# A recurrence cut into pieces: the test of agreement moved to step 98 of a piece

### What does this kernel compute?

```python
h = tokens(x, W, b, cls)                       # [2, 3137, 128]
h = concatenate([h, txt], axis=1)              # [2, 3649, 128]
h = h + lstms(layernorm(h))
h = h + mixture(layernorm(h))
...
def step(carry, inp):                          # one LSTM step, keras order of gates
    h, c = carry
    z = z_in + h @ U
    i, f, g, o = split(z, 4)
    c_new = sigmoid(f) * c + sigmoid(i) * tanh(g)
    h_new = sigmoid(o) * tanh(c_new)           # a masked step keeps h and c
...
x = lstm_layer(inputs, mask, W0, U0, b0)       # 256 units: X and Y, 128 each
latent = lstm_layer(x, mask, W1, U1, b1)       # 128 units: Z
```

### What was edited?

The state is kept and compared at step MEET = 98 of a piece. The second pass ends there, with 98 steps instead of 115, and saves its state as `mid` without a shift. The loop body goes on from it: steps 98 to 114, the shift by one piece, steps 0 to 97, and then the comparison with `mid`. The columns of the last piece are left out of the comparison, as no piece follows it. The first pass starts at step 21 instead of 25, and Z starts at step 66 instead of 75 of the second pass. The shift inside the body is made in two parts, of X and Y while Z does its last step, and of Z behind that; the comparison at the end of the body is split in the same way. The projections of the first X and Y step of a stretch are issued at the stretch's start and no longer at the end of the pass before it.

```diff
-WARM = ((25, NEVER, NEVER), (0, 9, 75))
+WARM = ((21, NEVER, NEVER), (0, 9, 66))
+TOKENS = 1 + (224 // PATCH) ** 2 + 512
+MEET = 98
...
-        def iterations(a, az):
-
-            for it in range(a, L + (az < L)):
-                yield (it if it < L else None), (it - 1 if it > az else None)
+            return sum(has_low(i, exact) for i in range(a, j + 1)) if j >= a else 0
+
+        def iterations(a, b, az):
+
+            for it in range(a, b + 1):
+                yield (it if it < b else None), (it - 1 if it > az else None)
+
+        def stretches(again):
+
+            if not again:
+                _, exact, az = WARM[1]
+                return ((0, MEET, exact, az, 0),)
...
+            return ((MEET, L, 0, MEET, 0), (0, MEET, 0, 0, L - MEET))
...
-            def one_pass(plain, a, exact, az, next_a, last=False):
+            def stretch(plain, a, b, exact, az, done):
                 def wait(sem, n):
                     if n > 0:
                         pe.wait_ge(sem, n)
 
-                for j, t in iterations(a, az):
+                for c in (X, Y):
+                    project(c, a, plain)
+                if done:
+                    pe.wait_ge(begun_done, 2)
+                for j, t in iterations(a, b, az):
...
+                        if done and t == a:
+                            pe.wait_ge(begun_done, 4)
...
-            nc.vector.memset(begun[:, :, :], 0.0)
+            nc.vector.tensor_copy(ends[:, 0:NC - NB], first[:, NB:])
+            nc.vector.tensor_copy(ends[:, NC - NB:], first[:, 0:NB])
...
+                def compare(group, n):
+
+                    for c in group:
+                        dve.wait_ge(full_ready[c], low_count(c, b - 1))
+                        dve.wait_ge(cell_ready[c], count(c, b - 1))
+                    for kind in range(2):
+                        cut = slice(3 * kind + group[0], 3 * kind + group[-1] + 1)
+                        nc.vector.tensor_tensor(near[:, cut, :], state[:, cut, :], mid[:, cut, :], ALU.subtract)\
+                            .then_inc(diff_done, 1)
+                    dve.wait_ge(diff_done, n + 2)
+                    for kind in range(2):
+                        cut = slice(3 * kind + group[0], 3 * kind + group[-1] + 1)
+                        nc.vector.copy_predicated(near[:, cut, :], wide(ends[:, :]).to_broadcast([P, len(group), NC]),
+                                                  wide(zeros[:, :]).to_broadcast([P, len(group), NC])).then_inc(zero_done, 1)
+                    dve.wait_ge(zero_done, 2 + n + 2)
+                    for kind in range(2):
+                        cut = slice(3 * kind + group[0], 3 * kind + group[-1] + 1)
+                        ins = nc.vector.tensor_tensor(near[:, cut, :], near[:, cut, :], near[:, cut, :], ALU.mult)
+                    ins.then_inc(shift_done, 1)
...
+                def follow(group, n):
+
+                    for c in group:
+                        dve.wait_ge(low_ready[c], low_count(c, b - 1))
+                        dve.wait_ge(cell_ready[c], count(c, b - 1))
+                    at, size = (0, 2 * k) if len(group) == 2 else (2 * k, k)
+                    moved = shifted[:, at:at + size, :]
+                    by_kind = moved.rearrange("p (k c) n -> p k c n", k=k)
+                    now = state[:, 0:3 * k, :].rearrange("p (k c) n -> p k c n", c=3)[:, :, group[0]:group[-1] + 1, :]
+                    nc.vector.tensor_copy(by_kind[:, :, :, NB:], now[:, :, :, 0:NC - NB])
+                    nc.vector.tensor_copy(by_kind[:, :, :, 0:NB], now[:, :, :, NC - NB:]).then_inc(shift_done, 1)
+                    dve.wait_ge(shift_done, n)
+                    nc.vector.copy_predicated(moved, wide(first[:, :]).to_broadcast([P, size, NC]),
+                                              wide(zeros[:, :]).to_broadcast([P, size, NC])).then_inc(zero_done, 1)
+                    dve.wait_ge(zero_done, n)
+                    begin = by_kind[:, 1, :, :]
+                    parts = [hist1[:, :, p, 0, :] if len(group) == 1 else hist[:, :, p, 0, :] for p in range(2)]
+                    nc.vector.tensor_copy(parts[0], begin)
+                    nc.vector.tensor_copy(now, by_kind).then_inc(begun_done, 1)
+                    dve.wait_ge(begun_done, 2 * n - 1)
+                    nc.vector.tensor_tensor(parts[1], begin, parts[0], ALU.subtract).then_inc(begun_done, 1)
...
-                    if t is not None and t > az:
+                    if again and t is not None and t > az:
...
+                    elif onward:
+                        follow((X, Y), 1)
+                    elif again:
+                        compare((X, Y), 0)
...
-                if az < L:
-                    high(Z, L - 1)
-                    whole(Z, L - 1)
-                    low(Z, L - 1)
-                    finish_z(L - 1)
...
-                moved = shifted[:, 0:kinds, :]
-                nc.vector.tensor_copy(moved[:, :, NB:], state[:, 0:kinds, 0:NC - NB])
-                nc.vector.tensor_copy(moved[:, :, 0:NB], state[:, 0:kinds, NC - NB:]).then_inc(shift_done, 1)
-                dve.wait_ge(shift_done, 1)
-                nc.vector.copy_predicated(moved, wide(first[:, :]).to_broadcast([P, kinds, NC]),
-                                          wide(zeros[:, :]).to_broadcast([P, kinds, NC])).then_inc(zero_done, 1)
-                dve.wait_ge(zero_done, 1)
-
-                nc.vector.tensor_copy(hist[:, :, 0, next_a % RING, :], shifted[:, 3:5, :])
-                nc.vector.tensor_copy(hist1[:, 0, 0, next_az % 2, :], shifted[:, 5, :])
-                nc.vector.tensor_copy(state[:, 0:kinds, :], moved).then_inc(begun_done, 1)
-                if last:
-                    nc.vector.tensor_tensor(near[:, :, :], shifted[:, 0:6, :], begun[:, :, :], ALU.subtract)\
-                        .then_inc(diff_done, 1)
-                dve.wait_ge(begun_done, 1)
-                nc.vector.tensor_tensor(hist[:, :, 1, next_a % RING, :], shifted[:, 3:5, :], hist[:, :, 0, next_a % RING, :],
-                                        ALU.subtract)
-                nc.vector.tensor_tensor(hist1[:, 0, 1, next_az % 2, :], shifted[:, 5, :],
-                                        hist1[:, 0, 0, next_az % 2, :], ALU.subtract).then_inc(begun_done, 1)
-                if last:
-
-                    dve.wait_ge(diff_done, 1)
...
+                close_z(b - 1)
+                if onward:
+                    follow((Z,), 2)
+                elif again:
+                    compare((Z,), 2)
+
+            def one_pass(plain, again):
+                for part in stretches(again):
+                    stretch(plain, again, *part)
...
+                nc.vector.tensor_copy(mid[:, :, :], state[:, 0:6, :]).then_inc(begun_done, 1)
```

More of the change, by code:

```diff
@@ L35 @@
 RING = 2
-SPLIT_PASS = 1
 FIRST_CHUNKS = 2 * FIRST_EXPERTS // CH
@@ L657, in lstms @@
     TERMS = ((0, 0), (1, 0), (0, 1))
+    assert MEET < L and (CHUNKS - 1) * L + MEET >= TOKENS
     with ExitStack() as ctx:
@@ L675, in lstms @@
         og = [state[:, 6 + c, :] for c in ALL]
-        begun = sb("begun", [P, 6, NC])
+        mid = sb("mid", [P, 6, NC])
+        ends = sb("ends", [P, NC], U32)
         shifted = sb("shifted", [P, 9, NC])
@@ L737, in lows @@
         def lows(a, j, exact):
-            return sum(has_low(i, exact) for i in range(a, j + 1))
-        def iterations(a, az):
-            for it in range(a, L + (az < L)):
-                yield (it if it < L else None), (it - 1 if it > az else None)
+            return sum(has_low(i, exact) for i in range(a, j + 1)) if j >= a else 0
[7 more added lines that the diff above has]
+            return ((MEET, L, 0, MEET, 0), (0, MEET, 0, 0, L - MEET))
         def half_chunk(h):
@@ L751, in half_chunk, with halves @@
             return (stage[:, c % SLOTS, e * FH:(e + 1) * FH], chunk_part(ew, c, 0)[:, e, :], chunk_part(ew, c, 1)[:, e, :])
-        def halves(number, j):
-            return [j - 4] if number == SPLIT_PASS and 0 <= j - 4 < 2 * FIRST_CHUNKS else []
+        def halves(again, j):
+            return [j - 4] if not again and 0 <= j - 4 < 2 * FIRST_CHUNKS else []
         @block.sync
@@ L813, in wait @@
                         pe.wait_ge(sem, n)
-                for j, t in iterations(a, az):
+                for c in (X, Y):
[3 more added lines that the diff above has]
+                for j, t in iterations(a, b, az):
                     if j is not None:
                         full = j >= exact
-                        nlow = lows(a, j - 1, exact)
-                        wait(high_ready[X], j - a)
+                        gone = done + j - a
+                        nlow = done + lows(a, j - 1, exact)
+                        wait(high_ready[X], gone)
                         recur(X, j, X, 0, full)
@@ L822, in one_pass @@
                             recur(Y, j, X, 0, full)
-                            wait(high_ready[Y], j - a)
+                            wait(high_ready[Y], gone)
```

(99 more changed lines are left out.)

### What did one profiled run look like?

One profiled execution on the slowest core, in us unless ns is written; L12 is line 12 of the kernel. 1 busy time (PEld: TensorE's weight loads), 2 busy tenths in 40 slices (PEclk: granted clock), 3 DMA queues, 4 the chain that ended last, 5 costly groups with the idle time before them and its releaser, 6 DMA issues. The chain is left out here.

```text
span 1289.1 us, 67181 instructions; the slowest of 8 cores (1272.1 to 1289.1 us)
## 1 busy us (share of the span) xinstructions
PE 1014.4 (79%) x27736; PEld 955.7 (74%) x27736; DVE 969.4 (75%) x5404; ACT 688.5 (53%) x3653; POOL 180.3 (14%) x377
## 2 busy tenths in 40 slices
PE   4577766558888889999799999999999923699910
PEld 3477755557777779999799999999999912699800
DVE  6588875549986668888688888888888877677634
ACT  4588865546664545555455555555555512465500
POOL 5244410000000000000000000000000030456372
PEclk9799997679999999999899999999999955699955
DMA  8300000033330000000000000000000020442210
GB/s 181 81 7 6 6 3 2 2 100 87 101 107 8 4 4 5 5 5 5 3 5 5 5 5 5 5 5 5 5 5 5 5 52 17 118 113 76 61 51 22
DMA packets 48378, 41.49 MB, mean 32 GB/s; under 512 B 5501, under 2 KB 41350, under 8 KB 48012
## 3 DMA queue, kind: packets, MB, share of 16 engines
q1 hardware_dynamic: 45117, 31.25, 9.6%
q0 software_dynamic: 2944, 5.82, 1.7%
HBM read 31.60 MB, written 5.45 MB: 29 GB/s over the span
## 5 line engine op out<-in xcount | busy, mean ns | idle before, releaser
L779 PE MATMUL zX<-hist,room 128*128 128x64 f16 x5376 | 240.4, 195 | 55.6 <-DVE hist L986 41.8
L779 PEld LDWEIGHTS zX<-hist,room 128*128 128x128 f16 x5376 | 190.1, 98 | 82.8 <-DVE hist L986 77.1
L779 PE MATMUL zY<-hist,room 128*128 128x64 f16 x5376 | 232.6, 194 | 0.0
L779 PEld LDWEIGHTS zY<-hist,room 128*128 128x128 f16 x5376 | 189.7, 98 | 0.0
L779 PE MATMUL zZ<-hist,w 128*128 128x64 f16 x3720 | 147.5, 193 | 0.0
L779 PEld LDWEIGHTS zZ<-hist,w 128*128 128x128 f16 x3720 | 132.7, 98 | 0.0
L779 PE MATMUL zX<-room 128*128 128x64 f16 x2772 | 120.5, 194 | 8.9 <-issue 8.9
L779 PE MATMUL zY<-room 128*128 128x64 f16 x2772 | 120.4, 194 | 4.0 <-issue 4.0
L779 PE MATMUL zZ<-RHS,bw 128*128 128x64 f16 x620 | 119.7, 193 | 2.9 <-DVE hist L995 2.9
L995 DVE TENSOR_TENSOR hist<-state,hist 128x64 f16<-128x64 f32 x599 | 111.9, 217 | 0.5
L1388 POOL MEMSET nhalf<- 128x4 f32 x1 | 0.1, 107 | 788.4 <-POOLq L658 788.4
(11 more groups left out here) (294 smaller groups left out, 2986.3 us busy)
## 6 DMA issues: line engine op xcount, KB each, us to landing
stage<-in_L_ffn_W SPq DMA_DIRECT2D x32, 512.0 KB, 4.4
yrows<-work SPq DMA_DIRECT2D x60, 64.0 KB
own<-x SPq DMA_DIRECT2D x115, 4.0 KB
room<-in_rows SPq DMA_DIRECT2D x2, 800.0 KB
room<-in_rows SPq DMA_DIRECT2D x4, 384.0 KB
stage<-in_L_attn_W SPq DMA_DIRECT2D x2, 512.0 KB, 7.0
stage<-in_L_attn_U SPq DMA_DIRECT2D x1, 1024.0 KB, 10.2
work<-zrows,tokens POOLq DMA_INDIRECT x60
```

Source lines behind the costliest of these rows:

```text
L779: return pe.matmul(out, weights, moving, start=start, stop=stop, skip_group_check=True)
```

### How long did it take before?

| what | before |
|---|---|
| time, median of 3 runs | 1293.9 us (1293.04 to 1295.61) |
| profiled execution, its own time | 1291.68 us |
| its span on the slowest core | 1289.1 us (the 8 cores: 1272.1 to 1289.1) |
| TensorE busy (share of the span) | 1014.4 us (79%) |
| VectorE busy | 969.4 us (75%) |
| ScalarE busy | 688.5 us (53%) |
| tanh of the cell state in passes two and on, X / Y / Z | 230 / 230 / 155 instructions |
| first and last of these for X | 265.9 and 1030.1 us |
| first and last for Z | 485.1 and 1034.8 us |

### What was predicted before the run?

The prediction took the time as steps times step length, in chains that cannot overlap with themselves. Its terms, -25.7 - 28.2 + 10.4 + 5 - 2, sum to -40.5 us, so 1253.4 us, range 1246 to 1260 us.

### Did it help?

Faster: a run takes 3.6% less time than it did.

The changed kernel takes 1247.65 us (median of 3 runs, 1244.84 to 1247.92) against 1293.9 us; the ratio is 0.964, 95% interval 0.9611 to 0.9669. That is 46.3 us less, in the range of 1246 to 1260 us, near its lower edge; 1253.4 us was the forecast.

A forecast was written before the change was run, and what follows sets the result against it.

The forecast's parts named there:

- 9 steps of X and Y: Second pass, Z starting at step 66 instead of 75: 9 steps of 2.86 us fall out, 25.7 us less.
- 8 steps of X, Y and Z: Second pass, 32 steps with Z instead of 40: 8 steps of 3.53 us fall out, 28.2 us less.
- The four steps added to the first pass: Late, low-clock end of the first pass: 4 more steps at 2.6 us each, 10.4 us more.
- this danger: X, Y or Z not settled at step 98, loop body runs twice: about 415 us more, 1670 us; chance of slower 0.04.
- The shift inside the body: Between steps 114 and 0: a step of Z alone and two VectorE shifts, partly hidden under it, 5 us more.
- The join of the second pass and the body: End of the second pass: the shift goes, but the first step's projections follow the branch; no net change.
- The end of the body: Loop's end: no shift, and X and Y compared under Z's last step; about 2 us less.

### Why was the prediction right, and what it missed?

**The main cause.** The kernel is 46.3 us faster because its chain of steps is shorter: 9 steps of X and Y and 8 steps of X, Y and Z fell out of the second pass. Between the starts of the tanh instructions these stages shrank by 25.8 us and 27.8 us, 53.6 us together, mean of the cores. The prediction had 25.7 and 28.2 us from step lengths of 2.86 and 3.53 us. With the new structure but the old starts, and the test at step 114, the mean span was 1277.2 us against 1279.4 us before, though one step of 3.5 us was gone; the full change brought it to 1235.4 us. The gain is steps, not the way in which passes are joined.

**The four steps added to the first pass** were to cost 10.4 us at 2.6 us each; the last tanh of the first pass starts 10.3 us later. That the two agree is partly luck. The 2.6 us came from 23 steps in a window of 60 us, but the pass was over at 253.6 us, over 6 us before the window ended: its steps take 2.45 us. From its first tanh to its last the pass grew by 9.8 us (227.8 to 237.6 us, mean of the cores), and the rest of the 10.3 us is a later start. The added steps weren't optional. With the first pass begun at step 25 and all else changed, the states did not agree at step 98, the body ran a second time (328 tanh of X instead of 213), and the kernel took 1661.4 us. The prediction named this danger at 1670 us and gave it 4 chances in 100. It did not occur, but it lay at most four steps away, and no row of the profile showed the margin.

**The shift inside the body** was to cost 5 us and cost 4.0 us over the body: 8.1 us pass from step 114 to step 0 instead of 3.5 us, and a little comes back, as the first step behind each join has no Z beside it (2.9 us). That the shifts partly hide under Z's last step was right: the shift of X and Y runs on VectorE from 641.85 to 643.5 us, while TensorE and ScalarE make the gates of Z's last step, and TensorE begins the recurrent products of step 0 at 643.90 without having waited for it. Z's shift holds back the first gates of X by 0.3 us at most. So the cost is less the shifts themselves than the order: Z's two last steps, and the projections of step 0 at a granted clock of 0.79, stand between step 114 and step 0.

**The join of the second pass and the body** was put at no net change, as the shift goes and the projections of the first step come behind the branch; its stage went from 12.8 to 12.3 us. TensorE's wait there shrank from 5.1 to 4.0 us on the profiled core, and the projections behind it take 1.3 us. It runs there at a granted clock of 0.50, which is its lower level of 1.2 GHz. The Trainium skill, "TensorE: Matmul & The Clock Gate", Part 1, says that the throttled clock is the default state and that activity releases it; the trace agrees, with 0.77 and 0.50 around that wait and 1.00 in the full middle of the body.

**The end of the body** was to give 2 us; the stages behind the last tanh of X gave 0.4 - 1.6 = -1.2 us. The test itself got shorter as forecast: from the last tanh of Z to the decision pass 5.4 us before and 3.4 us after, on every core, of which the later last tanh of Z takes 0.4 us back. From the decision to TensorE's first matmul of the mixture pass 5.7 us before and 6.2 us after (means of the cores), and that 0.5 us the forecast left out. The mixture behind it takes the same, 229.0 and 228.9 us.

**The step that was missing** is the sum's silence on the entry into the second pass. The prediction took steps 0 to 9 as untouched; with the way there from the first pass they took 33.8 us instead of 37.1 us. Before, TensorE stood still for 2.8 to 5.3 us on each core behind the 60th matmul after its branch, put down to "issue", with its inputs ready. With 32 instructions added to a branch that is never taken the stall came behind the 44th matmul; with the loads of the experts' weights held back it was gone, and the stage took 32.3 us. It is a wait for the next block of instructions, made late by those loads: in the kernel before, on all 8 cores, TensorE went on 1.3 to 1.5 us after the end of a 16 KB packet of instructions, and this packet started 7.7 us behind the one before it, against 3.5 us with the loads held back. The changed kernel mostly escaped the wait by the place of its code: its packet came 6.8 us behind the one before, but TensorE did not yet need it, and with 64 unused instructions added all eight cores waited, up to 3.6 us, and the stage took 36.3 us. So some 2.5 of the 3.3 us are luck of the layout, by this one trace of each kernel. With the entry at its old 37.1 us the mean would have moved by 40.7 us, close to the 40.5 us forecast; the other terms missed by 1.0 us or less each, and these misses cancel. The Trainium skill, "Runtime: NRT & Kernel Launch", Instruction fetch mechanics, says that an engine's sequencer fetches its next block by a DMA queue of its own while it runs the present one, and that a taken branch breaks that sequential prefetch. The traces agree, with 9 to 11 us of TensorE's idle time ahead of its first matmul behind the branch put down to "issue", and that matmul 1.3 to 1.6 us behind the end of a packet of instructions; by that page the crossing of a block is "mostly hidden", and here it cost 4.1 us on average before the change, so the measurement decides.

The rest of the distance, from 44.0 us for the mean core to 46.3 us in the timed medians, lies in which core ends last: behind the last tanh of Z the cores differ by up to 17.6 us before and 13.1 us after. Why is open.

### What carries over to other kernels?

In a chain of steps that can't overlap with itself, price a change as steps times step length, each stage with its own step, and look for what else changes only at the joins. A kernel that repeats until two runs agree has a cliff beside it: here four steps of warm-up, about 10 us, decided over another 416 us, and a profile of a run that passed the test doesn't show how near the edge is. Behind a branch, in the first steps of new code, a stall of an engine put down to "issue" while large loads start can be a wait for instructions. Packets of the kind "instruction" that end just ahead of where the engine goes on point to it, and moving code that never runs tells it from other waits. Here holding the loads back for some steps removed it (4.8 us of the stage), though the time of the whole kernel did not change beyond its noise.

### What was not expected of the hardware?

A transfer of instructions can be late because of transfers of data. The second 16 KB packet of instructions behind a branch started 7.7 us behind the first with loads of 512 KB under way, and 3.5 us behind it when those loads began some steps later. A stall of 2.8 to 5.3 us on TensorE vanished with this on all 8 cores, and it moved by 16 matmuls when 32 instructions that are never executed were put ahead of the code. A second round of the loop body began 18.4 us after the last tanh of X of the first, against 12.1 us for entering the body from the second pass; the 6.4 us hold the test and the jump back, and were not parted.
